# A fused graph-mixing kernel with top-p attention: running maximum, shorter top-p search, other order between the steps

**Profiler page.** One profiled execution on the slowest core, in us unless ns is written; L12 is line 12 of the kernel. 1 busy time (PEld: TensorE's weight loads), 2 busy tenths in 40 slices (PEclk: granted clock), 3 DMA queues, 4 the chain that ended last, 5 costly groups with the idle time before them and its releaser, 6 DMA issues.

```text
span 1927.8 us, 36888 instructions
## 1 busy us (share of the span) xinstructions
PE 1563.8 (81%) x11746; PEld 1354.5 (70%) x11746; DVE 1657.4 (86%) x3835; ACT 1284.9 (67%) x1130; POOL 1281.7 (66%) x2307
## 2 busy tenths in 40 slices
PE   6658888888488888889579788888888888988865
PEld 2447777777477777779548577777777777877755
DVE  6489998899898888887556899999999999999988
ACT  5757777777378776776165577777677677777721
POOL 2577777777467777775014777777777777777762
PEclk9879999999799999999789899999999999999987
DMA  2322222222122222222001422222222222222221
GB/s 62 88 88 86 76 76 78 78 81 80 53 80 78 72 81 80 84 83 64 20 1 51 126 86 82 77 73 77 73 86 86 78 84 88 86 80 76 75 72 45
DMA packets 158452, 144.05 MB, mean 75 GB/s; under 512 B 16752, under 2 KB 157168, under 8 KB 158192
## 3 DMA queue, kind: packets, MB, share of 16 engines
q1 hardware_dynamic: 158192, 141.17, 24.9%
HBM read 139.00 MB, written 2.10 MB: 73 GB/s over the span
## 4 chain that ended last, share of the span: by engine, by line
POOLq 33%; DVE 27%; issue 19%; PE 8%; DVEq 6%; ACT 2%; POOL 2%; ACTq 1%; DMA 1%; SPq 0%
POOLq L207 31%; DVE cand L557 6%; DVE e L535 6%; DVE win L554 6%; DVEq L617 2%; PE pv L912 2%; PE sacc L881 2%; DVE cand L574 2%; DVEq L596 1%; POOLq L249 1%; ACT junk L424 1%; PE aux L898 1%; PE sacc L849 1%; DVE top L569 1%; DVEq L558 1%
## 5 line engine op out<-in xcount | busy, mean ns | idle before, releaser
L442 ACT ACTIVATE pt<-aux 128x512 f32<-128x512 f32 x512 | 286.5, 596 | 375.6 <-PE aux L898 352.1
L416 ACT ACTIVATE junk<-e,stats 128x4096 uint8<-128x4096 f32 x128 | 474.7, 3709 | 20.1 <-POOL stats L248 16.7
L898 PE MATMUL aux<-ident,e 128*128 128x128 f32 x2048 | 324.1, 286 | 158.8 <-ACT pt L442 85.3
L898 PEld LDWEIGHTS aux<-ident,e 128*128 128x128 f32 x2048 | 247.4, 147 | 188.6 <-ACT pt L442 88.4
L407 ACT ACTIVATE e<-e,stats 128x4096 f32<-128x4096 f32 x64 | 237.5, 3710 | 194.0 <-DVE mx L540 193.9
L557 DVE MAX8 cand<-win 128x8 f32<-128x256 f32 x1040 | 353.0, 411 | 9.6
L535 DVE TENSOR_SCALAR_CACHE_REDUCE e<-lg 128x1024 f32<-128x1024 f32 x256 | 306.0, 1223 | 58.4 <-PE lg L863 45.8
L554 DVE SCALAR_TENSOR_TENSOR win<-e,stats 128x2048 f32<-128x2048 f32 x128 | 302.1, 2360 | 46.2 <-POOL stats L326 36.4
L881 PE MATMUL sacc<-hE,s_ring 128*128 128x129 f32 x2048 | 291.7, 282 | 37.5 <-DVE rx_sum L700 33.3
L912 PE MATMUL pv<-hE,pt 128*128 128x129 f32 x2048 | 285.6, 285 | 34.3 <-DVE xaE L683 34.3
L912 PE MATMUL pv<-xaE,pt 128*128 128x129 f32 x2048 | 281.1, 282 | 36.7 <-DVE hE L687 36.7
(11 more groups left out here) (174 smaller groups left out, 2025.0 us busy)
## 6 DMA issues: line engine op xcount, KB each, us to landing
s_ring<-in_adj_t SPq DMA_DIRECT2D x1024, 128.0 KB, 2.1
e<-in_x SPq DMA_DIRECT2D x4, 512.0 KB, 6.1
out<-e SPq DMA_DIRECT2D x8, 256.0 KB, 2.3
win<-in_u_t SPq DMA_DIRECT2D x4, 64.0 KB, 2.0
ident<-in_ident SPq DMA_DIRECT2D x1, 64.0 KB, 5.7
w<-in_w_tt SPq DMA_DIRECT2D x1, 64.0 KB, 3.6
k_hi<-in_gain SPq DMA_DIRECT2D x1, 64.0 KB, 9.2
k_hi<-in_shift SPq DMA_DIRECT2D x1, 64.0 KB, 5.5
```

The costliest lines, as they stand in the source:

```text
L416: a_(junk[:], ring(s, t)[:], ACT.Sign, bias=m[f"t{n}"][:, v:v + 1], scale=-1.0, accum_out=m[f"g{n}"][:, v:v + 1]).then_inc((g0_ready, g1_r ...
L442: a_(pt[idx % NPT][:], aux[i % 2][:], ACT.Copy).then_inc(tiles_copied, 1)
L898: last = tr(aux[q % 2][:, P * m:P * (m + 1)], buf[:, P * t:P * (t + 1)], ident[:])
```

**Old kernel.**

- time, median of three runs: 1929.31 us
- profiled execution, its own time: 1929.56 us
- span of the profile: 1927.8 us
- VectorE (DVE) busy: 1657.4 us, 86% of the span
- TensorE matmuls (PE) busy: 1563.8 us, 81%
- ScalarE (ACT) busy: 1284.9 us, 67%
- GpSimd (POOL) busy: 1281.7 us, 66%
- granted TensorE clock, mean: 0.938
- VectorE busy, 1100 to 1700 us (inside step 1): 558.4 of 600 us
- VectorE busy, 900 to 1020 us (between the steps): 66.6 of 120 us
- window copies, DVE line 554, waiting for GpSimd: 36.4 us in 3 waits, the longest 24.1 us

**Reference program.**

```python
def _top_p_attention(X, W1, W2, W3):
    q = X @ W1.T @ W2.T
    k = X @ W3.T
    probs = jax.nn.softmax(q @ k.T, axis=-1)
    idx = jnp.argsort(-probs, axis=-1)
    sp = jnp.take_along_axis(probs, idx, axis=-1)
    cs = jnp.cumsum(sp, axis=-1)
    keep_sorted = cs - sp < 0.9
    rows = jnp.arange(probs.shape[0])[:, None]
    mask = jnp.zeros(probs.shape, dtype=bool).at[rows, idx].set(keep_sorted)
    A = probs * mask
    return A / jnp.maximum(A.sum(-1, keepdims=True), 1e-12)

R = S + jnp.eye(N)                 # S is adj
R = R / R.sum(-1, keepdims=True)
Z, Xf, Xa = 0, h, h
for n in range(2):
    A = _top_p_attention(Xa, W1, W2, W3)
    Xf = R @ Xf
    Xa = A @ Xa
    Z = Z + Xf @ U1[n].T + Xa @ U2[n].T
t = h + Z
out = x + (t - mean(t)) / sqrt(var(t) + 1e-5) * ln_g + ln_b
```

**Modification.** Seven things change.

- The evacuation of the logits scales by -LS and takes a minimum against the running value of the earlier chunks of the tile (a per-partition operand), so the last chunk's accumulated value is already the bias of the exponential; the small instruction over four maxima goes, and each chunk is now followed by a drain.
- In the search, the comparison of the mass with `d` moves under the first rounds and is folded into `V8`; one product and the separate 32 x 32 transposes of the flags go (`apply_transpose` in the reduction).
- The identity term of R is added by TensorE (two matmuls with `ident` per unit) instead of a VectorE addition into `rx_sum`, which goes.
- The first two logits chunks of pair p+2 are issued at unit 10 of slot p's product loop, not at the head of slot p+1.
- Between the steps, the logits of pair 1 and their evacuation are interleaved with the first eight projections, and slot (1, 0) holds none; the feature transposes are placed earlier. `xT`, `xfT` and the input move to other ring buffers.
- The last pair of each step is windowed, searched and masked tile by tile.
- At the end, the (row - mean) * rstd of the final normalisation is done by ScalarE, with an offset from GpSimd, and `attended` of the last pair stands behind seven groups' statistics and four groups' outputs.

```diff
+                last = tt(r, r, NEGH.broadcast_to([P, 4]), ALU.pow)
+                if n >= GROUPS:
+                    pool.drain()
+                    mean = moments[:, 8 * g:8 * (g + 1)].rearrange("p (t m) -> p t m", m=2)[:, :, 0]
+                    offset = offsets[:, 4 * g:4 * (g + 1)]
+                    op(tt(offset, mean, r, ALU.mult))
+                    last = ts(offset, offset, -1.0, None, ALU.mult)
+                last.then_inc(ln_rstd, 1)
...
-                a_(buf[:], buf[:], ACT.Exp, bias=m["negm"][:, v:v + 1], scale=LS,
+                a_(buf[:], buf[:], ACT.Exp, bias=m["negm"][:, v:v + 1], scale=-1.0,
                    accum_out=m["z"][:, v:v + 1]).then_inc(z_ready, 1)
...
-                        for c in range(4):
+                        for c in range(CHUNKS):
                             xf_features(c)
                     exp(s, p + 1, 0)
                     exp(s, p + 1, 1)
-                    if (s, p) == (1, -1):
-                        for c in range(4, CHUNKS):
-                            xf_features(c)
...
+                if (s, p) == (STEPS - 1, PAIRS):
+                    transposed(2)
+                    for g in range(GROUPS - 1):
+                        transposed(2)
+                        final_normal(g)
                 transposed(16 - done)
+
+            def final_normal(g):
+
+                act.wait_ge(ln_rstd, GROUPS + g + 1)
+                for t in range(4 * g, 4 * (g + 1)):
+                    last = a_(rows_out[:, D * t:D * (t + 1)], row_tile(hE, t), ACT.Identity, bias=offsets[:, t:t + 1],
+                              scale=rstds[:, t:t + 1])
+                last.then_inc(fin_normal, 1)
...
+            final_normal(GROUPS - 1)
...
-                m = stat[pr % 3]
+                negm = stat[pr % 3]["negm"][:, v:v + 1]
                 for c in chunks:
                     i = gt * NCH + c
                     if gt >= RING:
                         dve.wait_ge(tiles_transposed, 8 * (gt - RING) + 2 * (c + 1))
                     dve.wait_ge(logits_ready, i + 1)
-                    v_.tensor_scalar(buf[:, CH * c:CH * (c + 1)], lg[i % 2][:], 1.0, None, ALU.mult, ALU.max,
-                                     accum_out=mx[:, c:c + 1]).then_inc(logits_read, 1)
-                dve.drain()
-                if NCH - 1 not in chunks:
-                    return
-                v_.tensor_scalar(mx[:, NCH:2 * NCH], mx[:, 0:NCH], -LS, None, ALU.mult, ALU.min,
-                                 accum_out=m["negm"][:, v:v + 1]).then_inc(max_ready, 1)
-                dve.drain()
+                    last = c == NCH - 1
+                    low = negm if last else mx[:, NCH * v + c:NCH * v + c + 1]
+                    v_.tensor_scalar(buf[:, CH * c:CH * (c + 1)], lg[i % 2][:], -LS,
+                                     mx[:, NCH * v + c - 1:NCH * v + c] if c > 0 else None, ALU.mult, ALU.min,
+                                     accum_out=low).then_inc(max_ready if last else logits_read, 1)
+                    dve.drain()
...
-                op(v_.tensor_reduce(LH[:, a:b], lh[:].rearrange("p (v c) -> p v c", v=2)[:, a:b, :], AX.X, ALU.add))
+                v_.tensor_reduce(LH[:, a:b], lh[:].rearrange("p (v c) -> p v c", v=2)[:, a:b, :], AX.X, ALU.add)
                 v_.tensor_reduce(V8[:, a:b], c3[:, a:b, :, 7], AX.X, ALU.max)
...
                     dve.drain()
+                    if r == 0:
+                        v_.tensor_tensor(A1[:, a:b], LH[:, a:b], d[:, a:b], ALU.is_le)
+                    if r == 1:
+                        v_.scalar_tensor_tensor(V8[:, a:b], A1[:, a:b], 4.0, V8[:, a:b], ALU.mult, ALU.add)
...
-                v_.tensor_tensor(A1[:, a:b], LH[:, a:b], d[:, a:b], ALU.is_gt)
                 dve.drain()
                 op(v_.tensor_reduce(TC[:, a:b], wn[:].rearrange("p (v c) -> p v c", v=2)[:, a:b, 0:w], AX.X, ALU.max))
-                op(v_.tensor_tensor(A2[:, a:b], TC[:, a:b], V8[:, a:b], ALU.is_ge))
-                op(v_.tensor_tensor(OK[:, a:b], A1[:, a:b], A2[:, a:b], ALU.mult))
+                op(v_.tensor_tensor(OK[:, a:b], TC[:, a:b], V8[:, a:b], ALU.is_ge))
...
-                op(v_.tensor_reduce(flags_i[i][:, 0:1], flags_t[i][:, 0:32], AX.X, ALU.min))
+                v_.tensor_reduce(flags_i[i][:, 0:1], flags[i][:], AX.X, ALU.min, apply_transpose=True)
...
-                window_search(s, pr % 3, (0, 1))
-                v_.transpose(flags_t[0][:], flags[0][:])
-                op(v_.tensor_tensor(TS, OK, TC, ALU.mult))
+            def settled(s, pr, tiles):
+
+                c = slice(tiles[0], tiles[-1] + 1)
+                window_search(s, pr % 3, tiles)
+                v_.tensor_tensor(TS[:, c], OK[:, c], TC[:, c], ALU.mult)
                 all_rows(0)
-                for v in range(2):
+                dve.drain()
+                for v in tiles:
...
-                w, wp = fw[s], D + 1 - s
-                prev = src_f[s][:, 2 * w * r:2 * w * (r + 1)].rearrange("p (t d) -> p t d", d=w)[:, :, 0:wp]
-                z3 = sacc[:, 0:2 * DE].rearrange("p (t d) -> p t d", d=DE)[:, :, 0:wp]
+                z3 = sacc[:, 0:2 * DE].rearrange("p (t d) -> p t d", d=DE)
                 ri = rinv[:, 2 * r:2 * r + 2]
-                t3 = by_tile(rx_sum[:], 2, DE)[:, :, 0:wp]
-                v_.tensor_tensor(t3, z3, prev, ALU.add).then_inc(rx_read, 1)
-                dve.drain()
                 if s == 0:
-                    op(v_.reciprocal(ri, t3[:, :, D]))
-                    v_.tensor_tensor(by_tile(xf[:, 2 * D * r:2 * D * (r + 1)], 2), t3[:, :, 0:D],
-                                     ri.unsqueeze(2).broadcast_to([P, 2, D]), ALU.mult)
+                    op(v_.reciprocal(ri, z3[:, :, D]))
+                    last = v_.tensor_tensor(by_tile(xf[:, 2 * D * r:2 * D * (r + 1)], 2), z3[:, :, 0:D],
+                                            ri.unsqueeze(2).broadcast_to([P, 2, D]), ALU.mult)
                 else:
                     for v in range(2):
                         row = row_tile(hE, 2 * r + v)
-                        v_.scalar_tensor_tensor(row, t3[:, v, :], ri[:, v:v + 1], row, ALU.mult, ALU.add)
+                        last = v_.scalar_tensor_tensor(row, z3[:, v, 0:D], ri[:, v:v + 1], row, ALU.mult, ALU.add)
+                last.then_inc(rx_read, 1)
...
-                if p + 1 < PAIRS:
+                if p + 1 < PAIRS and (s, p) != (1, 0):
                     evacuate(s, p + 1, 0)
                     evacuate(s, p + 1, 1)
                 if (s, p) == (1, -1):
-                    projected()
+                    for c in range(CHUNKS):
+                        evacuate(s, 1, c // NCH, [c % NCH])
+                        projected(c)
+                    for j in range(CHUNKS, PROJ):
+                        projected(j)
+                    dve.drain()
...
-                    for v in range(2):
-                        window(s, p, v, stat[p % 3]["hi"])
-                    if len(units) == 2:
-                        scaled(s, units[0])
-                    settled(s, p)
+                    if p < PAIRS - 1:
+                        for v in range(2):
+                            window(s, p, v, stat[p % 3]["hi"])
+                        if len(units) == 2:
+                            scaled(s, units[0])
+                        settled(s, p, (0, 1))
+                    else:
+                        for v in range(2):
+                            window(s, p, v, stat[p % 3]["hi"])
+                            settled(s, p, (v,))
...
-                dve.wait_ge(ln_rstd, GROUPS + g + 1)
-                for t in range(4 * g, 4 * (g + 1)):
-                    v_.tensor_scalar(rows_out[:, D * t:D * (t + 1)], row_tile(hE, t), moments[:, 2 * t:2 * t + 1],
-                                     rstds[:, t:t + 1], ALU.subtract, ALU.mult)
-                dve.drain()
+                dve.wait_ge(fin_normal, g + 1)
...
-            for g in range(GROUPS):
-                if g == GROUPS - 1:
-                    attended(STEPS - 1, PAIRS - 1)
+            for g in range(GROUPS - 1):
                 row_moments(g, lambda t: row_tile(hE, t))
-                if g > 0:
-                    normed(g - 1)
-            normed(GROUPS - 1)
+            for g in range(GROUPS - 4):
+                normed(g)
+            attended(STEPS - 1, PAIRS - 1)
+            row_moments(GROUPS - 1, lambda t: row_tile(hE, t))
+            for g in range(GROUPS - 4, GROUPS):
+                normed(g)
...
+                if s == 1:
+                    xf_transposes(0)
+                    xf_transposes(1)
...
+            def chunk_read(idx):
+
+                tile, c = divmod(idx, NCH)
+                if c == NCH - 1:
+                    pe.wait_ge(max_ready, tile + 1)
+                else:
+                    pe.wait_ge(logits_read, (NCH - 1) * tile + c + 1)
+
             def logits(s, pr, i):
...
-                                  start=t == 0 and m == 0, stop=t == T - 1, skip_group_check=True)
```

(110 more changed lines are left out.)

**Outcome.** Run time went down by 0.73%.

| | before | after |
|---|---|---|
| time, median of five runs | 1929.98 us | 1915.84 us |
| ratio | | 0.9927 (95% interval 0.9903 to 0.9951) |
| span of the profile | 1927.8 us | 1910.8 us |
| VectorE busy | 1657.4 us | 1634.7 us |
| GpSimd busy | 1281.7 us | 1276.7 us |

What follows compares the result with a forecast made beforehand. The prediction took VectorE to bound the kernel in both steps, so what leaves its list leaves the time. Terms of 26 + 10 + 7 + 6 + 3 = 52 us gave 1877 us, between 1856 and 1903.

Steps and rivals of the forecast that it cites:

- the list became 0.4 us shorter and not 0.8: VectorE's list in both steps: savings less added cost come to about 0.8 us per pair, 26 us over 32 pairs.
- the running minimum: Logits evacuation on VectorE: removing small reductions over maxima saves 0.7 us per pair; per-partition operands and drains cost 0.8 us.
- Dropping the addition of the identity term: VectorE, per pair of tiles: the addition into rx_sum goes with its gap, saving 0.5 us.
- The shorter search: VectorE's search, per pair: loses a transpose, a product and gaps, gains one small instruction; saves about 0.4 us.
- two chunks ahead give back 10 us: Step 0: issuing two logits chunks earlier cuts about 10 us from VectorE's 45.8 us of waits for logits.
- working the last pair tile by tile: Last pair: TensorE's work behind the last mask halves; the 21.5 us wait loses about 10, search costs 3, saving 7.
- moving the final normalisation to ScalarE: End of the kernel: 8 x 1.12 us of normalisation leave VectorE, less 3 us for the search, saving 6 us.
- 3 us between the steps: Between the steps: interleaving gives only 3 us, as pair 0's thresholds still arrive by the same chain.
- The side on which the time ended: Whole kernel: chance 0.91 for faster, 0.04 for within 0.3% and 0.05 for slower.

**Why the prediction was wrong.**

**The main cause: two lists held the same gain, and either alone was enough to hold it.** The forecast took VectorE, busy for 558.4 of 600 us in step 1, as the only limit and let every microsecond that leaves its list leave the time. First, the change put most of what it took off that list back on: per pair in step 1 the removed parts come to 1.65 us and the added ones to 1.24, so the list became 0.4 us shorter and not 0.8. Second, GpSimd's threshold arithmetic is a serial list of about the same length. In 600 us of step 1 GpSimd waited 6.3 us for other engines in the changed kernel, 4.9 before. Of the 0.4 us, 0.12 showed per slot, the stretch from one pair's masks to the next pair's (53.08 to 52.96 us).

Runs with and without each of the two show it. One variant leaves the running minimum out of the changed kernel; the other takes 17 or 18 drains per pair out of GpSimd's list and keeps its instructions, in another order. Each cell has the median time, its ratio to the kernel before that ran beside it, and how long 26 full slots, 13 of each step, took in the profiled execution:

| | GpSimd's list as it was | with fewer drains |
|---|---|---|
| kernel before | 1926.3 us, 1, 1397.3 us | 1916.9 us, 0.9946, 1393.2 us |
| changed kernel | 1915.8 us, 0.9927, 1393.3 us | 1904.6 us, 0.9891, 1390.1 us |
| changed kernel, without the running minimum | 1915.4 us, 0.9941, 1393.7 us | 1889.8 us, 0.9815, 1376.1 us |

Read down a column, the change won 4 us in the 26 slots as it was made, 4 without the running minimum, 3 with GpSimd's drains cut in both kernels, and 17 with both. So GpSimd's list alone does not explain the miss: with the cut in both kernels the change was worth no more than without it (12 us by the medians, 0.55% by the ratios, against 14 us and 0.73%), as VectorE's list then held the gain (GpSimd now waits 44 us of 600 for ScalarE). Nor does the running minimum alone. Read across, the drains are worth 25.5 us where VectorE's list is short and 11.3 where it is long (by the ratios, 1.26% and 0.36% of the time before, 24 and 7 us). The kernel with both is 36 us below the kernel before; some 9 of these the drains save in the kernel before too. Each slot sum is from one execution, so differences of 1 or 2 us among them say nothing; 17 against 4 does.

Why GpSimd's list is so long: its instructions work on two elements per partition, but are held while VectorE runs a large instruction with two SBUF inputs. The timelines of VectorE and GpSimd in the changed kernel:

```profile
1336.57 4.49 DVE L726 SCALAR_TENSOR_TENSOR e<-e,sm 128x4096 f32<-128x4096 f32 x1
1341.16 4.48 DVE L726 SCALAR_TENSOR_TENSOR e<-e,sm 128x4096 f32<-128x4096 f32 x1
```

```profile
1336.47 0.71 POOL L299 TENSOR_TENSOR stats<-stats,cst 128x2 f32<-128x2 f32 x1
1337.34 3.79 POOL L300 TENSOR_SCALAR stats<-stats 128x2 f32<-128x2 f32 x1 [0.16 <-issue]
1341.27 4.94 POOL L301 TENSOR_TENSOR stats<-stats,cst 128x2 f32<-128x2 f32 x1
1346.35 0.20 POOL L302 TENSOR_TENSOR stats<-stats 128x2 f32<-128x2 f32 x1
```

Line 301 takes 0.70 us at its shortest and 4.94 here, ending 0.6 us behind VectorE's second mask; line 300 ends 0.07 us behind the first. Between 1150 and 1750 us, 23 GpSimd instructions began within a mask, and 22 of them ended 0.04 to 0.57 us behind it. The Trainium skill ("GPSIMD Engine Reference", Specifications) says that the SBUF interfaces are shared with VectorE, with contention from its instructions with two SBUF inputs; these rows agree. A drain behind nearly each instruction adds gaps of 0.14 to 0.17 us.

The page before gave a hint: its chain of waits had GpSimd's sequencer at 33%, VectorE at 27%. It is a hint and no measure: with fewer drains in the kernel before, GpSimd still has 33% of the chain (its sequencer 21%, its instructions 12%), although it then waits 45 us of 600 for ScalarE. The short waits, 4.9 us in 600, say more.

**Rightly sized: what left VectorE's list.** Dropping the addition of the identity term was put at 0.5 us per pair: 5.1 us busy and 1.1 us of gaps for 12 of them, 0.52 us. The shorter search was put at 0.4; summed over its rows in step 1 it is 0.36.

**Mis-sized: the running minimum.** The forecast had it save 0.7 us per pair (the small reductions over four maxima) and cost 0.8 (a per-partition operand in six of eight evacuations, and a drain behind each). Per pair in step 1 the eight evacuations went from 9.6 us busy to 10.1 and their gaps, waits for TensorE left out, from 0.4 to 1.1. The instruction is 60 ns longer, and the drain costs more than a gap: without it the next evacuation can start before the last is over. The kernel before and the changed one, VectorE's timeline at the head of a slot of step 0:

```profile
579.02 1.23 DVE L535 TENSOR_SCALAR_CACHE_REDUCE e<-lg 128x1024 f32<-128x1024 f32 x1
...
580.17 1.22 DVE L535 TENSOR_SCALAR_CACHE_REDUCE e<-lg 128x1024 f32<-128x1024 f32 x1
...
583.21 1.22 DVE L535 TENSOR_SCALAR_CACHE_REDUCE e<-lg 128x1024 f32<-128x1024 f32 x1 [1.82 <-PE lg L863]
...
584.52 1.22 DVE L535 TENSOR_SCALAR_CACHE_REDUCE e<-lg 128x1024 f32<-128x1024 f32 x1
```

```profile
575.71 1.23 DVE L552 TENSOR_SCALAR_CACHE_REDUCE e<-lg 128x1024 f32<-128x1024 f32 x1
...
577.12 1.28 DVE L552 TENSOR_SCALAR_CACHE_REDUCE e<-lg,mx 128x1024 f32<-128x1024 f32 x1 [0.18 <-issue]
...
580.52 1.28 DVE L552 TENSOR_SCALAR_CACHE_REDUCE e<-lg,mx 128x1024 f32<-128x1024 f32 x1 [2.10 <-PE lg L893]
...
581.99 1.28 DVE L552 TENSOR_SCALAR_CACHE_REDUCE e<-lg,mx 128x1024 f32<-128x1024 f32 x1 [0.18 <-issue]
```

Start to start it was 1.15 us from chunk 0 to 1 and 1.31 from chunk 2 to 3, and is 1.41 and 1.47. Against 0.77 us saved (3.8, 2.0 and 3.4 us in all for 12 pairs), the net is a loss of some 0.5 us per pair, not 0.1. Put into the kernel before by itself, the running minimum cost 19 us (1945.9 beside 1926.5).

**Wrong: two chunks ahead give back 10 us.** TensorE was to form the first two logits chunks of a pair earlier, and VectorE to wait 10 us less for logits. Nothing came: these waits went from 45.8 to 50.3 us. The rows above say why: in both kernels chunks 0 and 1 were there in time, and the wait (1.82, then 2.10 us) falls on chunk 2, whose place in TensorE's list the change left alone. Over the whole kernel before, 39.3 of the 45.8 us stand in front of chunk 2 and 5.9 in front of chunks 0 and 1, so no more than 5.9 could be had. The forecast took the sum of the waits without asking which chunk had them. Moving chunks 2 to 5 ahead in the changed kernel was no cure (1946.7 us, 31 slower), so in what order TensorE would do best stays open.

**Wrong: 13 us from working the last pair tile by tile (7) and moving the final normalisation to ScalarE (6).** The two together lost 2.6 us in step 0 and 1.1 at the end. TensorE may overwrite the product bank only when the pair before has been read, and VectorE's list has that read behind the last mask. TensorE's timeline at the end of the changed kernel:

```profile
1877.40 2.09 PE L947 MATMUL pv<-xaE,pt 128*128 128x129 f32 x8 [18.75 <-DVE hE L702]
```

The last mask began at 1871.90 and the read at 1876.50; TensorE had stood still for 18.75 us and had all 16 units left. VectorE then waited 6.7 us at the end for their sum. With the read moved between the last pair's two tiles, step 0's end became 8 us shorter and step 1's did not, where ScalarE's list was the next block (TensorE waited 20.7 us for a copy, which stands behind a normalisation that waited 21.5 us for GpSimd); the whole kernel took 1913.8 us, no less beyond the noise.

**Wrong in the other direction: 3 us between the steps.** It was 15.9, more than the whole measured gain. The forecast took pair 0's thresholds, GpSimd's work, as what ends last there. In the kernel before, VectorE waited 8.3 us for the first projection:

```profile
1010.34 0.69 DVE L518 COPY xaE<-pv 128x512 f32<-128x512 f32 x1 [8.28 <-PE pv L849]
```

It waited 1.2 us for each of eight more, and afterwards 2.8 us for the logits of pair 1; no wait for GpSimd stands between 990 and 1070 us. The change puts pair 1's evacuations, about 10 us of work, into the wait before the projections and the gaps between them, and the slot that held them falls away. VectorE's nearest wait for GpSimd, 6.9 us at 906 us, belongs to the last pair of step 0. How much of the 15.9 us is the freed slot and how much the earlier feature transposes was not separated.

The side on which the time ended was forecast rightly, but by a sum whose terms were mostly not the ones that paid: had the part between the steps been 3 us as forecast, the profiled gain of 17 us would have been 4. That the gain came out clear of the noise is luck. What sets the somewhat longer slots of step 1 in the changed kernel (53.3 to 54.1 us among many of 52.6) was not found: they stay with fewer drains in GpSimd's list.

**What to carry to other kernels.**

An engine that is busy for 66% of the span, or 77% of a stretch, can still be full: look at how long it waits for others there (here 5 to 6 us in 600) before summing savings on the busiest engine. If two lists are about equally long, shorten both or expect little, and test the two alone and together; and a part that seems harmless beside a second limit may still be a loss that shows once that limit goes. Before a wait is booked as a gain, find the instruction that it stands in front of and everything in its releaser's list that comes first.

**What the runs showed of the hardware.**

- A GpSimd instruction on two elements per partition took 0.70 us alone and 4.94 us across a VectorE instruction with two SBUF inputs of 4096 elements per partition.
- Evacuations of 1.22 us followed one another in 1.15 to 1.31 us, start to start, without a drain between them. With a drain it was 1.41 us, and 1.47 where the first of the two had a per-partition operand (1.28 us).
- TensorE's wait of some 2.9 us for the product read was followed by the lower clock: in the changed kernel TensorE idled up to the read at 1145.3 us, and from 1145 to 1150 us the granted clock was 0.51 (1.2 GHz), against 1.00 in the 5 us before. With the read placed earlier the mean clock rose from 0.940 to 0.959, and the time fell by no more than the runs scatter (ratio 0.9920 after 0.9927), so the higher clock by itself won nothing here.
